# A decoder stack on one core: the softmax weights of the first cross attention turned as pairs of 64-row tiles

## The edit

Each transpose of a 128-row tile becomes two of 64 rows. The upper 64 tokens of all eight heads go to bank 4, the lower 64 to bank 5. The last transpose into each bank signals, so the semaphore counts two a unit, and the two waits on it count accordingly. The copy is still one instruction of 120 x 1024; it reads the banks in order and writes runs of 64 columns to where each half belongs.

```diff
--- before.py
+++ after.py
@@ -351,7 +351,7 @@
         UX = NB * KD * TS
         qx_done, qx_kept = signal("qx_done", NB), signal("qx_kept", NB)
         sx_done, mx_done, dx_done, px_done = (signal(n, UX) for n in ("sx_done", "mx_done", "dx_done", "px_done"))
-        tx_done, tx_kept = signal("tx_done", UX), signal("tx_kept", UX)
+        tx_done, tx_kept = signal("tx_done", 2 * UX), signal("tx_kept", UX)
         avx_done, ix_done, ox_kept = (signal(n, NB * KD) for n in ("avx_done", "ix_done", "ox_kept"))
         xb_done, yx_done = signal("xb_done"), signal("yx_done", TS)
 
@@ -754,8 +754,11 @@
                 else:
                     pe.wait_ge(qx_kept.sem, qx_kept.at(it, NB))
                 for h in range(HC):
-                    mm = pe.transpose(bank(4 + h // 4)[0:M, (h % 4) * P:(h % 4 + 1) * P], ex[:, n % 2, h, :], ident[:, :])
-                mm.then_inc(tx_done.sem, 1)
+                    for half in range(2):
+                        rows = slice(64 * half, 64 * (half + 1))
+                        mm = pe.transpose(bank(4 + half)[0:M, h * 64:(h + 1) * 64], ex[rows, n % 2, h, :], ident[rows, rows])
+                        if h == HC - 1:
+                            mm.then_inc(tx_done.sem, 1)
 
             def weigh_x(it, m, then=None):
                 b, c = m // KD, m % KD
@@ -1355,11 +1358,11 @@
                     act.activation(ex[:, n % 2, :, :], ex[:, n % 2, :, :], ACT.Exp).then_inc(px_done.sem, 1)
 
                 def keep_tx(n):
-                    act.wait_ge(tx_done.sem, tx_done.at(it, n + 1))
+                    act.wait_ge(tx_done.sem, tx_done.at(it, 2 * n + 2))
                     if n > 3:
                         act.wait_ge(avx_done.sem, avx_done.at(it, n // 2 - 1))
-                    act.copy(ext[:, n // 2 % 2, :, n % 2 * P:(n % 2 + 1) * P],
-                             PS[0:M, 4:6, :].rearrange("p a (h s) -> p (a h) s", s=P)).then_inc(tx_kept.sem, 1)
+                    act.copy(ext[:, n // 2 % 2, :, n % 2 * P:(n % 2 + 1) * P].rearrange("p h (f i) -> p f h i", f=2),
+                             PS[0:M, 4:6, :].rearrange("p f (h i) -> p f h i", i=64)).then_inc(tx_kept.sem, 1)
 
                 keep(it, "x1", 0)
                 if then is not None:
@@ -1848,7 +1851,7 @@
                                       ).then_inc(mx_done.sem, 1)
                     dve.wait_ge(mx_done.sem, mx_done.at(it, n + 1))
                     if n > 1:
-                        dve.wait_ge(tx_done.sem, tx_done.at(it, n - 1))
+                        dve.wait_ge(tx_done.sem, tx_done.at(it, 2 * n - 2))
                     dve.tensor_tensor(ex[:, n % 2, :, :].rearrange("p (g h) m -> p g h m", g=2), banks,
                                       maxx[:, n % 2, :].rearrange("p (g h o) -> p g h o", g=2, o=1).to_broadcast([P, 2, 4, M]),
                                       ALU.subtract).then_inc(dx_done.sem, 1)
```

## The computation

```python
q = split_heads(x @ Wq.T + bq)        # 8, 16, 256, 16
k = split_heads(ctx @ Wk.T + bk)      # 8, 16, 120, 16
v = split_heads(ctx @ Wv.T + bv)
attn = softmax(einsum('bhnd,bhmd->bhnm', q, k), axis=-1)
out = einsum('bhnm,bhmd->bhnd', attn, v)
x = layernorm(x + merge_heads(out) @ Wo.T + bo)
```

## The kernel as it stood

| | |
|---|---|
| median of the three runs | 1148.57 us |
| the profiled execution, its own time | 1147.14 us |
| its span in the profile | 1145.4 us |
| TensorE matmul busy, of the span | 92% |
| VectorE busy | 67% |
| ScalarE busy | 56% |
| GpSimd busy | 27% |
| mean granted TensorE clock | 0.983 |
| turn of the cross attention (L757), transposes in all | 256, eight a unit, 32 units |
| one transpose of it, weight load / matmul, median | 138 / 273 ns |
| one transpose of the self attention's turn (L649), median | 139 / 223 ns |
| copy of the turned weights (L1361), 120 x 1024, median | 994 ns, 32 times |
| copy of a half turned in 64-row tiles (L1309), 128 x 512, written in runs of 64, median | 585 ns |
| copy of a 128 x 512 tile written in one run (L1256), mean | 589 ns |
| VectorE's wait for the first weighing in the last pass, at 943.07 us (L1861) | 0.56 us; none at the next two score units and the next division |

### Its profile

How to read it: one execution, slowest core, us unless ns; L and a number is a source line. 1 busy time by engine, 2 the same in 40 slices (tenths; PEclk the granted TensorE clock), 3 DMA queues, 4 the chain that set the end, 5 groups by cost and what they waited for, 6 DMA issues and landing times.

```text
span 1145.4 us, 19009 instructions
## 1 busy us (share of the span) xinstructions
PE 1048.7 (92%) x6902; PEld 691.5 (60%) x6902; DVE 768.3 (67%) x1831; ACT 636.4 (56%) x1728; POOL 310.4 (27%) x666
## 2 busy tenths in 40 slices
PE   9999999997999999998899999999899997798774
PEld 4577557854566655774557755785456764576453
DVE  4584796578387587658568478566838668665844
ACT  2582655485486347558368255648548634545832
POOL 1264102341065302231117410224106620223110
PEclk9999999999999999999999999999999999899988
DMA  9250000000010000000000000000000000000000
GB/s 343 59 161 2 19 10 1 1 1 2 0 38 2 19 1 9 1 1 1 1 19 21 1 19 10 1 1 1 1 1 20 2 1 1 1 1 0 2 1 18
DMA packets 15947, 22.72 MB, mean 20 GB/s; under 512 B 2160, under 2 KB 13424, under 8 KB 15728
## 3 DMA queue, kind: packets, MB, share of 16 engines
q1 hardware_dynamic: 15408, 21.50, 5.7%
q10 hardware_dynamic: 448, 0.02, 0.0%
HBM read 19.42 MB, written 2.10 MB: 19 GB/s over the span
## 4 chain that ended last, share of the span: by engine, by line
PE 58%; DVE 20%; ACT 13%; issue 5%; POOL 2%; DMA 2%; SPq 0%; POOLq 0%; DVEq 0%; ACTq 0%
PE PS L519 8%; PE PS L506 5%; PE PS L915 4%; PE PS L683 4%; ACT work L1303 4%; PE PS L632 3%; PE PS L550 3%; PE PS L669 3%; ACT work L1529 3%; PE PS L884 2%; PE PS L649 2%; PE PS L960 2%; PE PS L494 2%; PE PS L775 2%; DVE maxx L1847 2%
## 5 line engine op out<-in xcount | busy, mean ns | idle before, releaser
L2192 POOL TENSOR_TENSOR rstd<-var,minus_half 128x2 f32<-128x2 f32 x64 | 45.9, 716 | 548.4 <-DVE var L1654 548.4
L1529 ACT ACTIVATE work<-PS,nmax 120x256 f32<-120x256 f32 x256 | 118.3, 487 | 17.1 <-DVE nmax L2077 16.5
L2077 DVE TENSOR_REDUCE nmax<-PS 120x2 f32<-120x512 f32 x128 | 82.4, 686 | 35.2 <-PE PS L915 34.6
L1714 DVE TENSOR_REDUCE nmax<-PS 128x2 f32<-128x512 f32 x128 | 82.4, 680 | 17.6 <-PE PS L632 17.3
L1303 ACT ACTIVATE work<-PS,nmax 128x256 f32<-128x256 f32 x176 | 81.4, 488 | 14.9 <-DVE nmax L1714 14.9
L2206 POOL TENSOR_SCALAR work<-work,inv 128x256 f32<-128x256 f32 x176 | 81.1, 479 | 0.0
L2187 POOL TENSOR_TENSOR pool_pause<-minus_half 128x1 f32<-128x1 f32 x96 | 28.5, 297 | 188.1 <-DVE inv L1721 97.8
L632 PE MATMUL PS<-work 64*128 64x256 f32 x512 | 70.0, 397 | 7.0 <-ACT work L1303 6.0
L1256 ACT COPY turned_a<-PS 128x512 f32<-128x512 f32 x24 | 14.1, 589 | 101.4 <-PE PS L494 101.4
L632 PEld LDWEIGHTS PS<-work 64*128 64x128 f32 x512 | 44.8, 187 | 26.7 <-ACT work L1303 15.1
L683 PE MATMUL PS<-wo,work 128*128 128x256 f32 x256 | 58.5, 384 | 0.0
(11 more groups left out here) (265 smaller groups left out, 2547.4 us busy)
## 6 DMA issues: line engine op xcount, KB each, us to landing
turned_x<-in_x_turned_dram SPq DMA_DIRECT2D x4, 512.0 KB, 3.6
xa<-in_x_dram SPq DMA_DIRECT2D x4, 512.0 KB, 4.1
out_dram<-x_room SPq DMA_DIRECT2D x4, 512.0 KB, 3.0
rows<-in_rows_dram SPq DMA_DIRECT2D x1, 1536.0 KB, 10.8
late<-in_L_attn_W_dram SPq DMA_DIRECT2D x2, 768.0 KB, 8.4
wv<-in_attn_v_dram SPq DMA_DIRECT2D x2, 512.0 KB, 5.6
wq<-in_attn_q_dram SPq DMA_DIRECT2D x1, 1024.0 KB, 9.0
wk<-in_attn_k_dram SPq DMA_DIRECT2D x1, 1024.0 KB, 11.0
```

The costliest lines, as they stand in the source:

```text
L1529: op = act.activation(e1[:, par, r, kv, :], bank(SCORE_1[r])[0:M, kv * S:(kv + 1) * S], ACT.Exp, bias=nmax1[:, par, r, kv:kv + 1], accum_o ...
L1714: dve.tensor_reduce(nmax0[:, u % 2, hh, :], bank(2 * (u % 2) + hh).rearrange("p (t s) -> p t s", t=TS), AX.X, ALU.max, negate=True).then_i ...
L2077: dve.tensor_reduce(nmax1[:, par, r, :], bank(SCORE_1[r])[0:M, :].rearrange("p (v s) -> p v s", v=2), AX.X, ALU.max, negate=True).then_inc ...
```

## Expected

The prediction took the first cross attention of a pass to be bound by VectorE and TensorE in turn. Savings of 3 x 1.5 + 0.8 = 5.3 us gave a forecast of 1143.3 us, range 1139 to 1148.

## Timing with the edit

New time over old: 0.9956, so close to no change.

| | before | after |
|---|---|---|
| median of 20 runs each | 1147.77 us | 1141.74 us |
| lowest to highest | 1145.55 to 1150.63 | 1138.93 to 1146.97 |
| ratio, 95% interval | | 0.9956 (0.9943 to 0.997) |
| span of the profiled execution | 1145.4 us | 1137.2 us |
| TensorE matmul / weight load busy | 1048.7 / 691.5 us | 1034.7 / 680.2 us |

The kernel became faster by 6.0 us in the medians; the interval of the ratio makes that 3.4 to 6.5 us. The means of the twenty runs, 1147.73 and 1142.72 us, lie 5.0 us apart; their ratio is the 0.9956 of the table. VectorE and ScalarE do as much work as before, and the rearranged copy costs nothing. TensorE alone does its part in less time.

A forecast was written before the change was run, and what follows sets the result against it.

The forecast's parts named there:

- The price of a turn: In the cross attention, a turn of sixteen 64-row transposes takes about 0.66 us in place of 1.04, 0.38 less.
- The copy: The copy of the turned weights keeps its 1024 columns, and writing runs of 64 was given no cost.
- Four turns of a pass: In the first pass four of eight turns lie on the chain of waits, 4.16 us together; the others end early enough.
- The three early turns: Three turns on the chain could give 1.14 us; VectorE waited 1.37 us for TensorE there, so 1.1 was counted.
- The last turn: The turn at 142.93 us, before the output projection and the last weighing on TensorE, gives its 0.38 us in full.
- The last pass: Without values of a next pass between, VectorE waits only once there; 0.4 + 0.4 us was counted.
- The sum: About 1.5 us in each of three passes plus 0.8 in the fourth, 5.3 us, expected to last to the end.
- The reason given for the short turn: The halves of each tile go through different rows of TensorE and into different banks, as in the self attention's 0.66 us.
- The way to a slower kernel: If halves did not overlap, sixteen transposes would take some 2 us, the kernel about 1164 us; chance of slower 0.04.

## Afterwards

### Why the prediction was right, and which of its terms were not

The main cause of the gain is that some of the eight turns of softmax weights in a pass, four in each of the first three passes and two in the last, stand on the path and became shorter: a turn of eight 128-row transposes took 1.04 to 1.09 us, one of sixteen 64-row transposes in alternating halves takes 0.64 to 0.69. With the third, fourth, fifth and eighth turn of each pass alone changed the kernel took 1140.65 us against 1147.07, and the stage was as short as with the whole change; with only the other four changed it took 1146.85 us, ratio 1.0001, and the stage was as long as before. The stage, from the first row maxima to the last reciprocal of a pass, went from 30.84 to 29.40 us in three passes and from 29.85 to 29.30 in the last, 4.9 us in sum. The medians differ by 6.0 us and the means of the same runs by 5.0, with an interval of 3.4 to 6.5 us, which holds the 4.9. What the medians show beyond it is not shown to come from the change: in six profiled kernels the rest of the program, the same in all, took between 1019.7 and 1026.0 us. The turn itself became shorter because its two halves, in different rows of TensorE, run side by side: in the same rows a 64-row transpose starts 59 ns after the last one, and the two of a pair start 3 to 38 ns apart.

The predicted time was 1143.3 us, the measured one 1141.74. Of the 1.6 us between, 0.8 are the kernel before, whose median was 1148.57 us in the three runs of the forecast and 1147.77 in twenty; the rest is the difference between 5.3 and 6.0 us.

Point by point:

- The price of a turn was taken from the self attention, where the same sixteen transposes took 0.66 us. Right: 0.64 to 0.69. Weights of 120 columns in place of 128 and an output of 120 partitions made no difference.
- The copy was given no cost. Right: 994 and 995 ns.
- Four turns of a pass were said to count and four not. Right, shown by making either four alone. In the last pass two of the four lie on the chain of waits, the third and the eighth.
- The three early turns were to give 1.1 us in a pass, as VectorE had waited 1.37 us for TensorE. From the first row maxima to the last the pass went from 21.70 to 20.43 us, so they gave 1.27. The term was too small: they gave 0.36, 0.36 and 0.55 us, where 0.38 had been taken for each. From the third turn, which started at 125.75 us before and at 125.99 after, to the next scores it was 128.60 - 125.75 = 2.85 us and is 128.48 - 125.99 = 2.49. In the rows below, from one unit's scores to the next, TensorE went from 132.35 - 128.60 = 3.75 to 131.87 - 128.48 = 3.39 us, and then from 136.24 - 132.35 = 3.89 to 135.21 - 131.87 = 3.34. In both of these units the turn now starts about 0.1 us sooner behind the scores. In the first of them the values behind the turn take that back, 1.98 us against 1.88; in the second the weighing of values stands there, and nothing takes it back. Of the three waits of VectorE 0.19 us were left.
- The last turn was to give its 0.38 us "in full". This step failed: it gives 0.17, and with that turn alone in pairs the stretch went from 30.84 to 30.67 us. From the turn's first weight load to the first one of the output projection behind it, it was 0.82 us before and is 0.65 now. The difference of two groups' durations is not the difference in when the next group can start, as the next group's weight loads begin before the last matmuls end.
- The last pass was to give 0.8 us. It gave 0.55, 0.4 for each part having been counted: about 0.37 for the early turns, and again 0.17 for the last one.
- The sum was 5.3 us, the stage gave 4.9. A term that was too small and two that were too large partly cancelled, which is luck.
- The reason given for the short turn was that the halves go through different rows of TensorE and into different banks. The rows are borne out. With all the upper halves first and then all the lower ones, a turn took 0.92 to 0.97 us and a pass saved 0.35 of 1.44 us; even there three lower transposes start before the last upper one. Without any overlap the sixteen would take about 1.10 us, an estimate from their pace of 59 ns, and the eight full ones took 1.04 to 1.09. A bank of its own for each half was not tested by itself.
- The way to a slower kernel was that the halves do not overlap, sixteen transposes "at the pace of the eight" in some 2 us a turn. The price was far too high: a 64-row transpose has a pace of 59 ns and not the 109 of a full one, so by the estimate above a turn without overlap would have taken 0.01 to 0.06 us more than one of eight, and not 1 us more.

The start of a turn behind the scores, in the timeline of TensorE and its loads, before the change and then after it (L746 the scores, L757 and L759 the turn, L538 the values):

```profile
128.60 0.30 PEld L746 LDWEIGHTS PS<-work 64*128 64x128 f32 x4 [0.41 <-issue]
128.60 1.07 PE L746 MATMUL PS<-work 64*128 64x480 f32 x4
...
129.61 0.85 PEld L757 LDWEIGHTS PS<-ident,work 128*120 128x120 f32 x8 [0.70 <-ACT work L1355]
...
130.54 1.88 PE L538 MATMUL PS<-wv,turned_x 128*128 128x512 f32 x4
...
132.35 1.08 PE L746 MATMUL PS<-work 64*128 64x480 f32 x4
...
136.24 1.08 PE L746 MATMUL PS<-work 64*128 64x480 f32 x4
```

```profile
128.48 1.07 PE L746 MATMUL PS<-work 64*128 64x480 f32 x4
...
128.99 0.14 PEld L759 LDWEIGHTS PS<-ident,work 64*120 64x120 f32 x2 [0.21 <-issue]
129.39 0.64 PE L759 MATMUL PS<-ident,work 64*120 64x64 f32 x16
...
129.95 1.98 PE L538 MATMUL PS<-wv,turned_x 128*128 128x512 f32 x4
...
131.87 1.07 PE L746 MATMUL PS<-work 64*128 64x480 f32 x4
...
135.21 1.07 PE L746 MATMUL PS<-work 64*128 64x480 f32 x4
```

The scores are themselves made of 64-row tiles. The first two loads of a 64-row turn start 0.4 us before its first matmul, while the scores still stream; the first load of the 128-row turn came only with its matmul, 1.01 us after the scores' start. The turn then begins 0.91 us behind the scores' start instead of 1.01, and takes 0.56 us to the start of the values instead of 0.93. The Trainium skill, "TensorEngine Tiling (Array Packing)", Key Properties, says that a change of tiling mode drains TensorE. The trace agrees as far as it goes. Where the height of the tiles changes from one group to the next with no wait between them, the load starts with the matmul: at the 128-row turn before, and after it at the values and at the output projection (142.52 us for both). Where it stays, the first load comes 0.10 us ahead (the projection before, 143.72 and 143.82 us) to 0.4 us. No run here isolates the change of mode.

### What to carry to other kernels

In this kernel a group of eight fp32 transposes of full tiles became about 0.4 us shorter by cutting each tile in two row halves, alternating between them, with a bank for each half, and the copy behind it put the halves together at no cost. The order matters: one half after the other kept only a quarter of the pass's gain, and none of it behind the last turn. It pays only where the turn ends last, so find those turns on the chain of waits and look at the waits of the engine that they feed. Measure what a shorter group frees from start to start, from its first weight load to the first weight load of the next group, and not by the ends of its matmuls; and see whether the next group became longer, as the values did by 0.10 us.

### What the runs showed of the hardware that was not expected

- The pace of a transpose follows its size: 109 ns from one start to the next for 128 rows and 128 columns, 59 ns for 64 rows and 64 columns in the same rows of TensorE. Eight tiles of 128 rows and 128 columns took 1.04 to 1.09 us, sixteen of 64 rows and 64 columns 0.92 to 0.97 us in order, and 0.64 to 0.69 us in alternation.
- TensorE did not start its matmuls strictly in the order of the program. With eight transposes of the upper rows ahead of eight of the lower in the program, the first lower one started at 129.59 us and the last upper one at 129.76 us; and a matmul of the next scores, in the upper rows, started at 121.56 us, ahead of three lower transposes of the turn before it.
- The stage, at a granted clock of 1.00 in all passes, repeats to 0.01 us over passes and kernels (30.84, 30.84, 30.85; 30.85, 30.85, 30.85), while the rest of the same program varied by 6.3 us between six profiled executions. An effect of 0.17 us, a seven-thousandth of the kernel, could be read from single traces in this way.
- Near 1000 us the granted clock was 0.79 over 32 us of one execution and 1.00 over the same work in the other, and that work took 5.1 us longer in the first, about as much as the change gives.
